# Expert blocks in pairs, GpSimd's scan work behind VectorE's inputs, and five groups in the second expert layer

## The edit

The diff, of the kernel's generator; one hunk that only adds the fifth run's name (2, 4) is left out. It does four things. PE, ACT and DVE work on expert blocks in pairs: a turn is dn of the two blocks of the last pair and then T of the two of the next, and ups of a pair are an event of their own, some half phases later. The dn of PE and the o of DVE stand ahead of the scan's work of the half phase, where they stood behind it. POOL makes arg k+1 only after P of chunk k-1, the additions of the scan move to other half phases, and its scatters stand behind its scan work, all in the first half phase where no scan is in its middle. Layer 2 has groups of 6, 4, 2, 2, 2 sequences: 31 + 23 + 15 + 15 + 15 blocks, 191 in all; the runs have new places, and there are 31 phases where there were 32.

```diff
--- before.py
+++ after.py
@@ -103,7 +103,7 @@
     HALVES = 16
     ROUNDS = H
     K = 2
-    GROUPS = {1: (4, 4, 4, 4), 2: (6, 6, 2, 2)}
+    GROUPS = {1: (4, 4, 4, 4), 2: (6, 4, 2, 2, 2)}
     group_of = {ly: [(g, q) for g, n in enumerate(sizes) for q in range(n)] for ly, sizes in GROUPS.items()}
     GT = {ly: T * max(sizes) for ly, sizes in GROUPS.items()}
     GTM = max(GT.values())
...
@@ -341,11 +341,16 @@
             route_pe[ly] = Progress(sem(f"route{ly}_pe"), ["cnt"])
             comb_dve[ly] = Progress(sem(f"comb{ly}_dve"), ["k0", "x"])
 
-        run_pe = Runs(sem("run_pe"), [["T0", "up0", "T1"] + [e for b in range(2, n) for e in (f"dn{b - 2}", f"up{b - 1}", f"T{b}")]
-                                      + [f"dn{n - 2}", f"up{n - 1}", f"dn{n - 1}"] for n in NBS])
+        def pair(r, j):
+
+            return range(max(2 * j, 0), min(2 * j + 2, NBS[r]))
+
+        PAIRS = [-(-n // 2) for n in NBS]
+        run_pe = Runs(sem("run_pe"), [[e for j in range(PAIRS[r] + 1) for e in [f"dn{b}" for b in pair(r, j - 1)]
+                                       + [f"T{b}" for b in pair(r, j)] + [f"up{b}" for b in pair(r, j)]] for r in range(len(RUNS))])
         run_act = Runs(sem("run_act"), [[f"h{b}" for b in range(n)] for n in NBS])
-        run_dve = Runs(sem("run_dve"), [["xT0", "xT1"] + [e for b in range(2, n) for e in (f"o{b - 2}", f"xT{b}")]
-                                        + [f"o{n - 2}", f"o{n - 1}"] for n in NBS])
+        run_dve = Runs(sem("run_dve"), [[e for j in range(PAIRS[r] + 1) for e in [f"o{b}" for b in pair(r, j - 1)]
+                                         + [f"xT{b}" for b in pair(r, j)]] for r in range(len(RUNS))])
 
         def block_at(n):
 
@@ -368,8 +373,8 @@
 
             return 16 * sum(len(range(parity, s, 2)) for s in STORES[:r + 1])
 
-        RUN_FIRST = {(1, 0): (6, 0, 40), (1, 1): (10, 0, 36), (1, 2): (14, 0, 36), (1, 3): (18, 0, 36), (2, 0): (20, 6, 42),
-                     (2, 1): (25, 0, 32), (2, 2): (27, 0, 17), (2, 3): (29, 0, 17)}
+        RUN_FIRST = {(1, 0): (6, 0, 34), (1, 1): (10, 0, 38), (1, 2): (14, 0, 38), (1, 3): (18, 0, 34), (2, 0): (20, 4, 42),
+                     (2, 1): (23, 0, 26), (2, 2): (25, 0, 17), (2, 3): (27, 10, 17), (2, 4): (29, 0, 17)}
 
 
 
@@ -378,8 +383,8 @@
             head[b], tail_a[b + 1] = b, b
             n = SCAN_FIRST + b
             front[n], middle[n + 1], tail_s[n + 2] = b, b, b
-        final = {n: [2 * (n - 24), 2 * (n - 24) + 1] for n in range(24, 32)}
-        PHASES = 32
+        final = {n: [2 * (n - 23), 2 * (n - 23) + 1] for n in range(23, 31)}
+        PHASES = 31
 
         def run_events(n, half):
 
@@ -387,8 +392,19 @@
             for r, run in enumerate(RUNS):
                 p, h, halves = RUN_FIRST[run]
                 k = (n - p) * HALVES + half - h
-                events += [(r, e) for e in range(NBS[r] + 2) if e * (halves - 1) // (NBS[r] + 1) == k]
+                steps = 2 * PAIRS[r] + 1
+                events += [(r, s // 2, s % 2) for s in range(steps) if s * (halves - 1) // (steps - 1) == k]
             return events
+
+        def turns(n, half):
+
+            return [(r, j) for r, j, up in run_events(n, half) if not up]
+
+        def ups(n, half):
+
+            return [(r, j) for r, j, up in run_events(n, half) if up]
+
+        assert all(len(run_events(n, half)) <= 1 for n in range(PHASES) for half in range(HALVES))
 
         def scatter_of(n):
 
@@ -625,25 +641,31 @@
                     pool.tensor_scalar(Abc[:], Abc[:], -1.0, None, ALU.mult).then_inc(c_pool, 1)
                     pool.wait_ge(c_pool, CONSTS + 1)
                 for half in range(HALVES):
-                    for ly, g in scatter_of(n):
-                        total = slots_of(ly, g)
-                        for m in range(half * total // HALVES, (half + 1) * total // HALVES):
-                            scatter_rows(ly, g, m)
                     if half == 0 and a is not None:
                         attn_residual(a)
+                    if half % 2 == 0 and half >= 2 and cm is not None:
+                        pool.wait_ge(*scan_dve.at(f"P{half // 2 - 1}", cm))
                     if half % 2 == 0 and half // 2 + 1 < CHUNKS and cm is not None:
                         scan_exponents(cm, half // 2 + 1)
                     if half == 14 and c is not None:
                         scan_exponents(c, 0)
-                    if half == 1 and ct is not None:
+                    if half == 0 and ct is not None:
+                        pool.wait_ge(*scan_dve.at(f"P{CHUNKS - 1}", ct))
+                        scan_sum(ct, 5)
+                    if half == 2 and ct is not None:
                         scan_sum(ct, 6)
-                    if half == 3 and ct is not None:
+                    if half == 4 and ct is not None:
                         scan_sum(ct, 7)
                         scan_skip(ct)
-                    if half == 5 and c is not None:
+                    if half == 6 and c is not None:
                         scan_rest(c)
-                    if half in (7, 9, 11, 15) and cm is not None:
-                        scan_sum(cm, half // 2 - 2)
+                    if half in (8, 10, 12) and cm is not None:
+                        scan_sum(cm, half // 2 - 3)
+                    for ly, g in scatter_of(n):
+                        total = slots_of(ly, g)
+                        spread = HALVES if cm is not None else 1
+                        for m in range(half * total // spread, min((half + 1) * total // spread, total)):
+                            scatter_rows(ly, g, m)
                     if cn is not None and half in GATHER_HALVES:
                         gather_rows(1, cn, half - GATHER_HALVES[0])
                     if half in FINAL_HALVES:
@@ -754,9 +776,9 @@
                 act.activation(hid[:, b % 2], hb[b % 2][:], ACT.Relu).then_inc(*run_act.done(f"h{b}", r))
 
             def run_half(n, half):
-                for r, e in run_events(n, half):
-                    if 1 <= e <= NBS[r]:
-                        hidden(r, e - 1)
+                for r, j in ups(n, half):
+                    for b in pair(r, j):
+                        hidden(r, b)
 
             def phase(n):
                 a, at, c, cm, ct = (m.get(n) for m in (head, tail_a, front, middle, tail_s))
@@ -1068,11 +1090,14 @@
                 dve.tensor_copy(eos[:, j % 2, o:o + P], hb[b % 2][:, 0:P]).then_inc(*run_dve.done(f"o{b}", r))
 
             def run_half(n, half):
-                for r, e in run_events(n, half):
-                    if e >= 2:
-                        block_out(r, e - 2)
-                    if e < NBS[r]:
-                        block_xT(r, e)
+                for r, j in turns(n, half):
+                    for b in pair(r, j):
+                        block_xT(r, b)
+
+            def run_outs(n, half):
+                for r, j in turns(n, half):
+                    for b in pair(r, j - 1):
+                        block_out(r, b)
 
             def phase(n):
                 a, at, c, cm, ct = (m.get(n) for m in (head, tail_a, front, middle, tail_s))
@@ -1123,6 +1148,7 @@
                                 route_rows(ly, group_of[ly][b][0])
                     if half == 15 and ct is not None:
                         prep_norm(2, ct)
+                    run_outs(n, half)
                     if half % 2 == 1 and cm is not None:
                         scan_inputs(cm, half // 2)
                     if half % 2 == 0 and half >= 4 and cm is not None:
@@ -1347,14 +1373,18 @@
                     last = pe.matmul(hb[b % 2][:, 0:P], hid[:, b % 2, f], wring[:, n % WR, 1, f], start=(k == 0), stop=(k == FC - 1))
                 last.then_inc(*run_pe.done(f"dn{b}", r))
 
+            def run_downs(n, half):
+                for r, j in turns(n, half):
+                    for b in pair(r, j - 1):
+                        block_down(r, b)
+
             def run_half(n, half):
-                for r, e in run_events(n, half):
-                    if e >= 2:
-                        block_down(r, e - 2)
-                    if 1 <= e <= NBS[r]:
-                        block_up(r, e - 1)
-                    if e < NBS[r]:
-                        block_T(r, e)
+                for r, j in turns(n, half):
+                    for b in pair(r, j):
+                        block_T(r, b)
+                for r, j in ups(n, half):
+                    for b in pair(r, j):
+                        block_up(r, b)
 
             def phase(n):
                 a, at, c, cm, ct = (m.get(n) for m in (head, tail_a, front, middle, tail_s))
@@ -1393,6 +1423,7 @@
                     for ly, b in ((1, at), (2, cp)):
                         if half == 14 and b is not None and last_of_group(ly, b):
                             route_counts(n, ly, group_of[ly][b][0])
+                    run_downs(n, half)
                     if half == 0 and ct is not None:
                         scan_sums(ct, 7)
```

(2 more changed lines are left out.)

## What the kernel has to compute

```python
x = x + attention(layernorm(x), ...)       # 16 heads, softmax over 256
x = x + experts(layernorm(x), gate_w, w1, w2)
x = x + selective_scan(layernorm(x), ...)  # 16 states
x = x + experts(layernorm(x), gate_w, w1, w2)

def experts(x, gate_w, w1, w2):            # 8 experts, 128 -> 512 -> 128
    top_vals, top_idx = top_k(x @ gate_w, 2)
    combine = einsum('tke,tk->te', one_hot(top_idx, 8), softmax(top_vals))
    h = relu(einsum('td,edf->etf', x, w1))
    return einsum('etd,te->td', einsum('etf,efd->etd', h, w2), combine)

def selective_scan(u, delta, A, B, C, D):
    dA_cumsum = exp(reverse_cumsum(shifted(delta * A)))
    xs = cumsum(delta * u * B * dA_cumsum) / (dA_cumsum + 1e-12)
    return einsum('bldn,bln->bld', xs, C) + u * D
```

## Baseline

| | before |
|---|---|
| median of 3 runs | 1480.7 us (1479.33 to 1482.92) |
| the profiled execution | 1479.08 us, span 1477.4 us |
| busy: PE / PE weight load | 1064.1 us (72%) / 744.5 us (50%) |
| busy: DVE / ACT / POOL | 940.9 us (64%) / 716.9 us (49%) / 637.2 us (43%) |
| mean granted PE clock | 0.783 of full speed |
| middle of the scan (first to last of ACT's E) | 332.7 us to 1268.2 us, 16 phases |
| HBM traffic | 125.39 MB read, 28.77 MB written |

### Its profile

The page is one execution under the profiler, slowest core; times in us unless marked ns, Lnnn a source line. Parts: engine busy times, 40 slices in busy tenths (PEclk is TensorE's granted clock), DMA queues, the critical chain, the costliest instruction groups (busy, mean ns, idle before and its releaser), DMA issues.

```text
span 1477.4 us, 18305 instructions
## 1 busy us (share of the span) xinstructions
PE 1064.1 (72%) x5080; PEld 744.5 (50%) x5080; DVE 940.9 (64%) x2925; ACT 716.9 (49%) x2034; POOL 637.2 (43%) x683
## 2 busy tenths in 40 slices
PE   3787798788878868788865575777786557875472
PEld 2455477656556434465542354546663225665362
DVE  4566755676777878777789756665669856631312
ACT  4777766767656646566653233433444323221010
POOL 3200400162433546443457685544456786242424
PEclk9555579957999556799975798979996659998786
DMA  9000334223332020232302243354540216576562
GB/s 260 26 0 1 119 99 145 83 95 92 114 90 68 11 70 22 74 121 79 94 13 76 73 151 100 100 164 132 153 122 12 80 36 190 162 211 207 173 192 84
DMA packets 102837, 151.17 MB, mean 102 GB/s; under 512 B 9840, under 2 KB 73712, under 8 KB 102608
## 3 DMA queue, kind: packets, MB, share of 16 engines
q1 hardware_dynamic: 89856, 129.72, 28.8%
q0 software_dynamic: 8528, 18.19, 4.2%
q10 hardware_dynamic: 4352, 2.10, 0.5%
HBM read 125.39 MB, written 28.77 MB: 104 GB/s over the span
## 4 chain that ended last, share of the span: by engine, by line
PE 44%; DVE 26%; POOL 9%; issue 8%; ACT 8%; DMA 3%; SPq 1%; POOLq 0%; DVEq 0%; ACTq 0%
PE sc_bank L1275 10%; DVE Pw L932 9%; PE h_bank L1347 8%; PE h_bank L1338 7%; PE sc_bank L1216 4%; PE mix_bank L1199 3%; POOL xg L605 3%; DVE nmx_b L877 3%; ACT sc_bank L689 3%; PE prep_bank L1199 2%; POOL gbuf L618 2%; PE prep_bank L1183 2%; ACT hid L754 2%; ACT qk L680 2%; DVE X L1052 2%
## 5 line engine op out<-in xcount | busy, mean ns | idle before, releaser
L1275 PE MATMUL sc_bank<-Pw,upto 128*128 128x512 f32 x256 | 191.2, 838 | 167.2 <-DVE Pw L932 166.8
L754 ACT ACTIVATE hid<-h_bank 128x512 f32<-128x512 f32 x184 | 109.8, 597 | 381.4 <-PE h_bank L1338 380.7
L689 ACT ACTIVATE sc_bank<-sc_bank,nmx_b 128x256 f32<-128x256 f32 x512 | 227.2, 446 | 61.4 <-DVE nmx_b L877 60.3
L1347 PE MATMUL h_bank<-wring,hid 128*128 128x128 f32 x1472 | 223.1, 298 | 36.0 <-ACT hid L754 35.4
L932 DVE SCALAR_TENSOR_TENSOR Pw<-rings,bc_b,du_b 128x128 f32<-128x128 f32 x512 | 229.6, 508 | 15.2 <-ACT rings L731 15.1
L1347 PEld LDWEIGHTS h_bank<-wring,hid 128*128 128x128 f32 x1472 | 195.5, 204 | 85.7 <-ACT hid L754 54.7
L877 DVE TENSOR_REDUCE nmx_b<-sc_bank 128x2 f32<-128x512 f32 x256 | 172.8, 683 | 68.4 <-PE sc_bank L1216 67.6
L1338 PE MATMUL h_bank<-xT,wring 128*128 128x128 f32 x1472 | 207.5, 287 | 1.9 <-DVE xT L1059 1.9
L1338 PEld LDWEIGHTS h_bank<-xT,wring 128*128 128x128 f32 x1472 | 191.6, 203 | 5.5 <-DVE xT L1059 4.9
L605 POOL DMA_INDIRECT xg<-xnb,pos x128 | 127.9, 999 | 124.4 <-DVE pos L1035 86.7
L572 POOL TENSOR_TENSOR ysum<-ysum,rings 128x512 f32<-128x512 f32 x64 | 81.9, 1280 | 228.1 <-DVE rings L943 227.9
(11 more groups left out here) (165 smaller groups left out, 1558.2 us busy)
## 6 DMA issues: line engine op xcount, KB each, us to landing
wring<-wcat SPq DMA_DIRECT2D x184, 512.0 KB, 3.5
stage<-xg SPq DMA_DIRECT2D x40, 256.0 KB, 4.7
yg<-eos SPq DMA_DIRECT2D x40, 256.0 KB, 4.2
wcat<-in_w SPq DMA_DIRECT2D x16, 256.0 KB, 5.8
X<-in_x SPq DMA_DIRECT2D x16, 128.0 KB, 5.8
xg<-xnb,pos POOLq DMA_INDIRECT x128, 2.3
gbuf<-yg,pos POOLq DMA_INDIRECT x128, 3.0
out<-X ACTq DMA_DIRECT2D x16, 128.0 KB
```

Of the source, the lines that this page charges most:

```text
L689: last = act.activation(s[:, c * L:(c + 1) * L], s[:, c * L:(c + 1) * L], ACT.Exp, bias=nmx_b[:, b % 2, c, r:r + 1], accum_out=Z_b[:, b % ...
L754: act.activation(hid[:, b % 2], hb[b % 2][:], ACT.Relu).then_inc(*run_act.done(f"h{b}", r))
L1275: last = pe.matmul(sc[2 + k % 2][:], w[:], v, start=(m == 0), stop=(m == len(products) - 1))
L1347: last = pe.matmul(hb[b % 2][:, 0:P], hid[:, b % 2, f], wring[:, n % WR, 1, f], start=(k == 0), stop=(k == FC - 1))
```

## Expected

The prediction took the loop over DVE's Pw and PE's sums to bound the scan's middle, with the end as second stage: 1480.7 - 45 (Pw) - 53 (end) + 15 (moved blocks) = 1398 us, 8 in 10 between 1345 and 1440.

## Timing with the edit

The kernel now needs 8.7% less time.

The changed kernel takes 1355.43 us (median of 8 runs, 1348.34 to 1358.2) where the kernel before took 1482.07 us (8 runs, 1479.33 to 1486.21). The ratio is 0.9135, 95% interval 0.9112 to 0.9158: 126.6 us faster.

The account below looks back on a forecast made before the run.

Parts of the forecast that it names:

- POOL no longer stretches DVE's Pw: Middle of the scan: POOL's products wait behind Pw, which falls from 508 to about 270 ns; 45 us counted as won.
- the end of the kernel by smaller groups: After the scan's last inputs: only two runs of 15 blocks left, 144 us instead of 197, 53 less.
- the expert blocks that move into the scan: Before the scan's end: 22 more blocks, about 57 us of PE, mostly into idle time; 15 us charged.
- the pairs of blocks at zero: Expert blocks: pairs take out the waits for hid but make PE's pieces longer; counted at zero.
- The reading of the stalls: Middle of the scan: long Pw, four in 3.76 us against 1.05, come from DVE and POOL working in SBUF together.
- 120 us off Pw: DVE's time in the scan: 512 Pw x 0.24 us saved, about 120 us, of which 45 counted as won.
- A share of the chain (9%): Pw carries 9% of the chain of waits, so a bit over a third of its saving was counted, 45 us.
- The feared cost: Pairs make PE's pieces longer, set against the waits for hid that they take out; together zero.
- The 39.95 us: End of the kernel before: time taken for one run of 15 blocks, used as 2 x 40 us for the new end.
- The strongest way to end slower: Scan: new loop through PE, POOL and ACT, 6.5 us in each of 16 phases, 104 us, near 1502; slower overall 0.06.

## Afterwards

### Why the prediction came out right, and which of its terms were wrong

The forecast was 1398 us, with a range of 1345 to 1440: 45 us won because POOL no longer stretches DVE's Pw, 53 won in the end of the kernel by smaller groups, 15 lost to the expert blocks that move into the scan, and the pairs of blocks at zero. The time is 1355.43 us. Direction and range hold, and the gain was 126.6 us where 84 were forecast. The reading of the stalls was right. That the sum landed within the range is partly luck: POOL's part was worth 65.8 us and not 45, the pairs 44.7 and not 0, and the groups, with what they cost the scan, 4.7 and not 38, so errors in both directions offset each other.

**What made the kernel faster.** The main cause is that POOL's work was moved out of the time in which DVE makes the scan's inputs Pw, 46.5 + 19.3 us; the second is the pairs of expert blocks with dn and o ahead of the scan's work, 44.7 us:

| what was changed back in the new kernel | time | cost |
|---|---|---|
| POOL's waits for P taken out | 1401.92 us | 46.5 us |
| POOL's additions and scatters at their old places | 1374.73 us | 19.3 us |
| blocks one by one, dn and o behind the scan's work | 1400.1 us | 44.7 us |
| of it: pairs kept, dn and o behind the scan's work | 1384.12 us | 28.7 us |
| groups of 6, 6, 2, 2 in layer 2 | 1360.12 us | 4.7 us |

The four parts come to 115.2 of the 126.6 us. No run assigns the other 11.4 us; an interaction of the parts and the spread of the runs (the changed kernel's own runs span 10 us) can both be in it, and the first two costs share one of POOL's two waits.

**POOL no longer holds up DVE's Pw (right, and the main cause): 46.5 + 19.3 us.** The forecast read the long Pw as DVE and POOL working in SBUF at the same time. The traces bear it out. In the kernel before, four Pw took 3.84 us in one place, with two operations of POOL in them (timeline: start us, us, engine, line, operation):

```profile
1220.25 3.84 DVE L932 SCALAR_TENSOR_TENSOR Pw<-rings,bc_b,du_b 128x128 f32<-128x128 f32 x4
1221.18 1.27 POOL L569 TENSOR_TENSOR ysum<-rings 128x512 f32<-128x512 f32 x1
1222.39 1.27 POOL L557 TENSOR_TENSOR rings<-Rs_b,Abc 128x512 f32<-128x512 f32 x1
1224.01 1.11 DVE L943 SCALAR_TENSOR_TENSOR rings<-sc_bank,bc_b,rings 128x128 f32<-128x128 f32 x4
1224.13 0.50 PEld L1275 LDWEIGHTS sc_bank<-Pw,upto 128*128 128x128 f32 x2 [7.37 <-DVE Pw L932]
```

1.11 us for the four themselves and 2 x 1.27 for POOL's two operations give 3.65. PE's weight load stood idle 7.37 us for the result. In the changed kernel POOL's operation starts as Pw ends:

```profile
1100.96 1.13 DVE L954 SCALAR_TENSOR_TENSOR Pw<-rings,bc_b,du_b 128x128 f32<-128x128 f32 x4
1102.17 1.27 POOL L585 TENSOR_TENSOR ysum<-rings 128x512 f32<-128x512 f32 x1 [8.93 <-DVE Pw L954]
```

Sorted over the whole timelines by what POOL did meanwhile, for those groups of four that were recorded in one piece (number of groups; mean, longest us; overlap with a TENSOR_TENSOR of POOL over 0.3 us, or under 0.02). The weighing is DVE's operation on the sums; it has the same form but reads them from PSUM:

| four DVE operations | POOL's TENSOR_TENSOR overlaps | only its indirect DMA overlaps | neither |
|---|---|---|---|
| Pw (both tensors in SBUF), before | 55; 2.68, 4.53 | 15; 1.13, 1.14 | 54; 1.12, 1.14 |
| Pw, after | 21; 2.75, 5.20 | 24; 1.12, 1.13 | 73; 1.13, 1.21 |
| weighing (one tensor in PSUM), before | 18; 1.12, 1.12 | 22; 1.11, 1.12 | 84; 1.12, 1.17 |
| weighing, after | 69; 1.12, 1.17 | 32; 1.11, 1.13 | 18; 1.12, 1.12 |

POOL does as much as before; the overlap moved from the operation that stalls to the one that doesn't. It did not move wholly: 55 stalled groups lost 55 x (2.68 - 1.12) = 86 us before, and 21 still lose 21 x (2.75 - 1.13) = 34 us, which are still in Pw's busy time. The Trainium skill, page "SBUF — State Buffer", section "Who interferes with whom", says that a DVE instruction with two SBUF inputs contends with a GpSimd instruction that reads SBUF, through the read interface that the two engines share, and that one with at most one SBUF input, outside the 2-port perf modes, does not; this trace agrees on both, with 2.68 us against 1.12 us.

**How much a stalled Pw costs (mis-sized twice).** The forecast took 120 us off Pw, because four took 1.05 us in the chain and it divided by four; and it took a bit over a third of that, 45 us, as won. Both were off. The median Pw is recorded with 345 ns though four take 1.13 us together, so neighbouring records overlap; the mean of 508 ns had 163 ns to lose and not 240, and lost 99. And the share is all of it, not a third. That 45 us stand beside the 46.5 us of the waits is therefore luck, two errors that cancel:

| | Pw's busy time | time of the kernel |
|---|---|---|
| wait alone put into the kernel before | -40.3 us | -40.7 us |
| both waits out of the changed kernel | +44.5 us | +46.5 us |
| additions and scatters at their old places | +23.9 us | +19.3 us |

Each microsecond by which Pw was stalled cost about one in the end. It is one link of the scan's loop, and PE waits in order behind it, with the expert blocks' matmuls behind the sums; but idle time of PE is only part of it. With the wait alone in the kernel before, the middle of the scan was 48.5 us shorter, and 24.7 of them are busy time of PE on the same 3166 matmuls, at a granted clock of 0.83 of full speed against 0.81. With both waits out of the changed kernel it was 51.6 us longer, 23.0 of them busy time on the same 3539 matmuls, at 0.83 against 0.85. The matmul of a sum (128x512) has a median of 592 ns where the clock stood at its upper level, 2.4 GHz, and 1061 ns at the lower, 1.2 GHz. Why the clock was granted higher with shorter stalls no run shows. With POOL's additions and scatters at their old places the clock stayed (0.86) and PE was busy no longer (695.2 against 700.7 us), so those 19.3 us are idle time. So the rate of one for one is what three runs gave, and not a rule. A share of the chain (9%) says how often a step was last, not what part of its excess can be had back.

**Pairs of blocks, counted at zero (the term that failed most): 44.7 us.** The forecast saw the waits for hid go and set longer pieces of PE against them. The traces show two gains. In the end of the kernel, where the scan is done, a pair of blocks takes 4.47 us (ups begin at 1300.90 and 1305.37 us), 2.24 us a block, where single blocks took 2.74 us each (dn at 1288.27 and 1291.01 us): the relu and the copies of one block run under the matmuls of the other. And with dn ahead of the scan's work and T behind it, T waits less for DVE's copy of the last result: putting dn and the copy back behind the scan's work raised that wait from 16.8 to 42.8 us and the kernel by 28.7 us. The feared cost, longer pieces of PE that delay the sums, was not seen: with pairs and dn ahead DVE waited 1.6 us in all for the sums that it weighs, and PE waited for Pw 111 us with dn ahead and 123 us with dn behind.

**The end, 53 us less (right in size, wrong in what made it).** From the last Pw to the end the kernel took 196.7 us and takes 144.3, 52.4 less, against 53 forecast. POOL's eight scatters, two runs of 15 blocks and a gap came as drawn up, but the total is met so closely because errors offset: the stretch ahead of the first run took 34 us and not 28, since eight gathers stand in it too, the gap 13 us and not 8, the runs 40 and 37 us and not 40 each, and what follows 20 us and not 28. The 39.95 us that the forecast took for a run before the change are a stretch in which POOL waited while that run went on; its matmuls ran from 1340.88 to 1386.79 us. As for the cause, with the old groups put back and all else kept, the time after the scan's last E was 192.7 us and not 209.2, so 34.5 of the 51.0 us by which that stage shrank are the groups' and the rest is mostly the pairs' (171.1 us with the new groups and single blocks, against 158.2).

**The 22 blocks that moved into the scan, charged with 15 us: 29.4 us.** With the old groups the middle of the scan takes 839.6 us instead of 869.0. That is 1.3 us for each of 22 or 23 blocks, whose up and dn take 2.19 us of PE ((218.3 + 199.1) / 191). The two middles show why: PE is busy 700.7 us instead of 660.0, 40.8 us more, and idle 168.3 us instead of 179.7, so idle time took in only 11.4 of them. That this is so because the blocks stand in order between the sums is argued and not shown. So the new groups, forecast to win 53 - 15 = 38 us, win 4.7 us by the medians, and the intervals of the two ratios (0.9153 to 0.9209, 0.9112 to 0.9158) overlap.

The strongest way to end slower, a new loop through POOL, ACT and PE, did not come: POOL waited 263.7 us for Pw, but ACT waited for POOL's products 80.3 us in all, as before (79.6 us), and DVE's Pw for ACT only 3.1 us (15.1 before).

### What to carry to other kernels

Look at the median and the longest as well as the mean duration of a short DVE operation that reads two tensors in SBUF: when, as here, its median is 345 ns, its mean 508 and its longest 3048, ask what POOL did meanwhile, and make POOL wait until DVE has turned to an operation that reads PSUM; a wait on an engine with time to spare won 41 us for two lines, part of them as shorter matmuls at a higher granted clock. Where two chains of small steps share in-order engines, put other work between the producer that frees a buffer and its next user, on both engines. And a shorter end bought with more work in the stage before it must be charged by that stage's bottleneck, not by the idle time of the engine: of 40.8 us of added work PE's idle time took in 11.4.

### What the runs showed of the hardware that was not expected

The stall falls almost wholly on DVE: POOL's products took 1252 to 1445 ns before and 1258 to 1385 ns after, the same median within 5 ns, while a single Pw lasted up to 3048 ns (before) and 3322 ns (after). In the kernel before, the 41 products that ran during a Pw for over 0.3 us had a median of 1283 ns, the others 1272. The longest Pw of each kernel had two operations of POOL in it, one right behind the other, and did not end between them. POOL's indirect DMAs (about 1 us each in the profile) never lengthened a Pw: 1.13 us for four under them, 1.12 without.

The faster run of blocks comes close to the weights' loads. A load of the ring, 512 KB, is a link of the chain for 5.64 and 5.13 us in the two last runs of 15 blocks, at 2.24 us a block (512 KB in 2.24 us is 234 GB/s), and none is at 2.74 us a block in the last runs before. But PE itself stood still for these loads only 0.3 us in both runs together, so they are not yet what limits it.

PE's granted clock rose from 0.783 to 0.802 of full speed in the mean. With single blocks put back it was 0.802 too, and the kernel took 1400.1 us, so the pairs' part owes it little (PE was busy 1050.0 us there and is 1043.0 with the pairs); with POOL's waits out it was 0.788, PE was busy 1066.5 us, and there the clock is part of the difference.
